# An adaLN transformer layer on eight cores: the front with ScalarE's diagonals, another load order and V products cut for transposes

**Trace summary.** How to read it: one execution, slowest core, us unless ns; L and a number is a source line. 1 busy time by engine, 2 the same in 40 slices (tenths; PEclk the granted TensorE clock), 3 DMA queues, 4 the chain that set the end, 5 groups by cost and what they waited for, 6 DMA issues and landing times.

```text
span 1493.8 us, 23836 instructions; the slowest of 8 cores (1471.6 to 1493.8 us)
## 1 busy us (share of the span) xinstructions
PE 1377.8 (92%) x8080; PEld 718.2 (48%) x8080; DVE 571.4 (38%) x974; ACT 539.9 (36%) x799; POOL 388.0 (26%) x540
## 2 busy tenths in 40 slices
PE   4499999999998887699989999999999999999996
PEld 3244323333332244344647557567566576486463
DVE  6453566656433388113222132232232232332322
ACT  0575878778777756110111202202111111111010
POOL 2452222222221256621231230221121221212221
PEclk9999999999999999799989999999999999999999
DMA  9830565564343397998968968967977788679682
GB/s 288 205 103 15 140 142 119 150 156 113 72 71 85 67 285 262 153 161 168 174 133 186 172 148 171 179 161 154 194 177 151 168 188 144 166 168 166 154 283 101
DMA packets 67427, 235.09 MB, mean 157 GB/s; under 512 B 12000, under 2 KB 12016, under 8 KB 66928
## 3 DMA queue, kind: packets, MB, share of 16 engines
q0 software_dynamic: 43088, 155.25, 54.6%
q1 hardware_dynamic: 19616, 65.73, 13.6%
q10 hardware_dynamic: 4608, 12.58, 2.5%
HBM read 327.88 MB, written 46.19 MB: 250 GB/s over the span
## 4 chain that ended last, share of the span: by engine, by line
PE 73%; DMA 10%; DVE 5%; ACT 5%; issue 4%; another core or an unknown queue 1%; POOL 1%; DVEq 0%; ACTq 0%; POOLq 0%; SPq 0%
PE S L700 35%; PE z L747 9%; PE ut L747 8%; PE ut L508 6%; PE S L567 5%; PE z L591 4%; PE z L596 3%; ACT PT L894 2%; DMA xw<-x 2%; DMA xt<-x 2%; DMA wqk<-wqk 1%; DMA y<-XR,il_s 1%; DMA wm<-wmod 1%; PE S L526 1%; ACT xn L832 1%
## 5 line engine op out<-in xcount | busy, mean ns | idle before, releaser
L700 PE MATMUL S<-XgT,ring 128*128 128x384 bf16 x2048 | 334.3, 326 | 6.5 <-DVE act L1235 2.9
L940 ACT ACTIVATE sil<-S 128x384 f32<-128x384 f32 (+2 forms) x240 | 109.2, 456 | 633.8 <-PE S L700 583.4
L1235 DVE TENSOR_TENSOR act<-sil,S 128x384 bf16<-128x384 f32 (+2 forms) x240 | 122.2, 510 | 422.8 <-PE S L700 390.8
L700 PEld LDWEIGHTS S<-XgT,ring 128*128 128x128 bf16 x2048 | 200.2, 98 | 138.9 <-issue 7.5
L700 PE MATMUL S<-Hb,shw 128*128 128x256 bf16 (+1 forms) x1792 | 231.1, 291 | 7.7 <-DVE act L1235 4.8
L894 ACT ACTIVATE PT<-S 128x1024 bf16<-128x1024 f32 x224 | 212.9, 1029 | 47.5 <-PE S L567 46.9
L700 PEld LDWEIGHTS S<-Hb,shw 128*128 128x128 bf16 x1792 | 175.7, 98 | 62.9 <-issue 18.1
L315 POOL DMA_DIRECT2D ring<-wrt x168 | 89.8, 538 | 393.5 <-PE S L700 337.7
L1349 POOL TENSOR_SCALAR_AFFINE_SELECT PT<-PT 128x256 bf16<-128x256 bf16 x128 | 67.8, 538 | 269.8 <-ACT PT L894 218.4
L567 PE MATMUL S<-Qb,Kb 64*128 64x512 bf16 (+3 forms) x640 | 115.0, 353 | 14.5 <-ACT PT L894 11.9
L508 PE MATMUL ut<-Hb,wqk 128*128 128x512 bf16 x512 | 122.5, 384 | 3.5 <-DMA wqk<-wqk 3.5
(11 more groups left out here) (111 smaller groups left out, 1274.0 us busy)
## 6 DMA issues: line engine op xcount, KB each, us to landing
ring<-wrt POOLq DMA_DIRECT2D x168, 512.0 KB, 6.9
wm<-wmod SPq DMA_DIRECT2D x32, 512.0 KB, 6.2
wbf<-wrt POOLq DMA_DIRECT2D x24, 512.0 KB, 5.8
shw<-wsh POOLq DMA_DIRECT2D x24, 512.0 KB, 13.4
ring<-wbf POOLq DMA_DIRECT2D x24, 512.0 KB, 6.6
wf<-wmod SPq DMA_DIRECT2D x16, 512.0 KB, 10.5
xt<-x ACTq DMA_DIRECT2D x16, 512.0 KB, 10.1
xw<-x SPq DMA_DIRECT2D x16, 512.0 KB, 5.6
```

What stands on the lines that cost most here:

```text
L700: mm = e.matmul(out, w[:, m * 1024 + dc * 128: m * 1024 + (dc + 1) * 128], rhs, start=(dc == 0), stop=(dc == DC - 1), skip_group_check=True)
L940: e.activation(sil[q % 2][:, 0:n], S2[q % 2][:, 0:n], AF.Silu).then_inc(a_sl, 1)
L1235: e.tensor_mul(act[:, a0 + ic * n:a0 + (ic + 1) * n], sil[q % 2][:, 0:n], S2[q % 2][:, 512:512 + n]).then_inc(v_act, 1)
```

**Timings so far.**

| what | value |
|---|---|
| time, median of 3 runs | 1496.51 us (1494.68 to 1500.39) |
| profiled execution, its own time | 1495.36 us |
| span of its slowest core, core 7 | 1493.8 us (other cores from 1471.6) |
| PE busy | 1377.8 us (92%) |
| ACT, DVE, POOL busy | 539.9, 571.4, 388.0 us |
| chain that ended last | PE 73%, DMA 10%, DVE 5%, ACT 5%, issue 4% |
| granted PE clock, mean of core 7 | 0.983 |

**Reference program.**

```python
mod = (silu(c) @ wmod).reshape(8, 6, 1, -1)
sa, ca, ga, sb, cb, gb = (mod[:, i] for i in range(6))
ga, gb = (sign(g) * maximum(abs(g), 0.25) for g in (ga, gb))   # sign(0) = 1
h = layernorm(x) * (1 + ca) + sa
k, q, v = (einsum('ihd,bpd->biph', W, h) for W in (W_K, W_Q, W_V))
attn = softmax(causal(q @ k.T) / 8)
x = x + ga * (attn @ v) @ W_O.T
h = layernorm(x) * (1 + cb) + sb
top_id = argmax(h @ gate_w); score = sigmoid(max(h @ gate_w))
shared = swiglu(h, sh_gate, sh_up, sh_down)
routed = swiglu(h * score, rt_gate[top_id], rt_up[top_id], rt_down[top_id])
x = x + gb * (shared + routed)
```

**Patch.** ACT makes the diagonals in place of DVE, and copies sa from PSUM after the tenth of them. The x loads go from ACT's queue to SyncE's (SP): tiles 0 and 1 after 13 modulation columns, tile 2 after 15, tiles 3 and 4 when the third quarter of the V weights has landed, tiles 5 and 6 when the fourth has, and the rest as their buffers come free. The V weights are asked for after 14 columns in place of 12 and have a semaphore for each quarter; the first V product waits quarter by quarter. The first Q and K weights are asked for by POOL in the turn of tile 2 in place of right after the V weights. ACT makes the rs of tile t right before it normalises tile t; before, it made that of t + 1 first. The copy of 1 + ca stands behind the normalisation of tile 0. The transposes of tile t + 1 stand inside the V product of tile t, after its first 6 of 8 steps for tile 0 and after 4 for the others; before, they stood ahead of it. ACT's copy of V stands ahead of its copy of the turned tile.

```diff
--- before.py
+++ after.py
@@ -253,7 +253,7 @@
         d_bc = [sem(f"d_bc{i}") for i in range(6)]
         ld_x = [sem(f"ld_x{i}") for i in range(NXT)]
         d_cast = sem("d_cast")
-        ld_wv = sem("ld_wv")
+        ld_wv = [sem(f"ld_wv{i}") for i in range(4)]
         ld_qk = [sem(f"ld_qk{i}") for i in range(2)]
         ld_xw = [sem(f"ld_xw{i}") for i in range(4)]
         st_xw = [sem(f"st_xw{i}") for i in range(4)]
@@ -272,8 +272,8 @@
             "a_ln", "a_rs", "g_nm", "a_nx", "v_mul", "g_h"))
         p_T, a_T, p_v, a_v, p_u, v_u, g_one, v_eps = (sem(n) for n in (
             "p_T", "a_T", "p_v", "a_v", "p_u", "v_u", "g_one", "v_eps"))
-        v_dg, p_bc, a_bc, g_ones = (sem(n) for n in (
-            "v_dg", "p_bc", "a_bc", "g_ones"))
+        a_dg, p_bc, a_bc, g_ones = (sem(n) for n in (
+            "a_dg", "p_bc", "a_bc", "g_ones"))
 
         p_s, a_exp, g_sel, p_pv, v_za, v_zb = (sem(n) for n in (
             "p_s", "a_exp", "g_sel", "p_pv", "v_za", "v_zb"))
@@ -383,9 +383,28 @@
                                 .rearrange("p o n -> p (o n)")
                                 ).then_inc(d_bc[v], 16)
 
+                def load_x(t):
+                    e.dma_start(xt[t % NXT][:],
+                                x_h.ap()[t * 128:(t + 1) * 128, :]
+                                ).then_inc(ld_x[t % NXT], 16)
+
                 e.dma_start(identb[:], identb_h.ap()).then_inc(d_id, 16)
                 for n in range(2 * DC):
                     load_wf(n)
+                e.wait_ge(v_mod, 13)
+                load_x(0)
+                load_x(1)
+                e.wait_ge(v_mod, 15)
+                load_x(2)
+                e.wait_ge(ld_wv[2], 16)
+                load_x(3)
+                load_x(4)
+                e.wait_ge(ld_wv[3], 16)
+                load_x(5)
+                load_x(6)
+                for t in range(NXT, NB):
+                    e.wait_ge(a_nx, t - NXT + 1)
+                    load_x(t)
 
                 e.wait_ge(p_v, NB // 2)
                 for dst, src in ((ustrict, ustrict_h), (onesb, onesb_h),
@@ -484,7 +503,7 @@
                 e.wait_ge(g_ones, 1)
                 for n in range(2 * DC):
                     v, c = n // DC, n % DC
-                    e.wait_ge(v_dg, n + 1)
+                    e.wait_ge(a_dg, n + 1)
                     for hf in range(2):
                         mm = e.matmul(
                             S2[v][:, hf * 512:(hf + 1) * 512]
@@ -513,15 +532,16 @@
                                       skip_group_check=True)
                     mm.then_inc(p_u, 1)
 
-                def project_v(t):
-                    if t == 0:
-                        e.wait_ge(ld_wv, 64)
-                    e.wait_ge(a_T, t + 1)
-                    if t < 2:
-                        e.wait_ge(a_bc, t + 1)
-                    else:
-                        e.wait_ge(a_v, t - 1)
-                    for dc in range(DC):
+                def project_v(t, dcs):
+                    if dcs[0] == 0:
+                        e.wait_ge(a_T, t + 1)
+                        if t < 2:
+                            e.wait_ge(a_bc, t + 1)
+                        else:
+                            e.wait_ge(a_v, t - 1)
+                    for dc in dcs:
+                        if t == 0 and dc % 2 == 0:
+                            e.wait_ge(ld_wv[dc // 2], 16)
                         for hf in range(2):
                             mm = e.matmul(
                                 S2[t % 2][:, hf * 512:(hf + 1) * 512],
@@ -530,9 +550,10 @@
                                    dc * D + (hf + 1) * 512],
                                 start=(dc == 0), stop=(dc == DC - 1),
                                 skip_group_check=True)
-                    mm.then_inc(p_v, 1)
-
-                for t in range(NB):
+                    if dcs[-1] == DC - 1:
+                        mm.then_inc(p_v, 1)
+
+                def turn_h(t):
                     e.wait_ge(g_h, t + 1)
                     if t >= 2:
                         e.wait_ge(a_T, t - 1)
@@ -543,14 +564,17 @@
                             .bitcast(BF16),
                             hb[t % 2][:, dc * 128:(dc + 1) * 128], identb[:])
                     tr.then_inc(p_T, 1)
-                    if t:
-                        project_v(t - 1)
-                    if t and t % 4 == 0:
-                        unit(2 * (t // 4 - 1))
-                        unit(2 * (t // 4 - 1) + 1)
-                project_v(NB - 1)
-                unit(6)
-                unit(7)
+
+                turn_h(0)
+                for t in range(NB):
+                    cut = 6 if t == 0 else 4
+                    project_v(t, range(0, cut))
+                    if t + 1 < NB:
+                        turn_h(t + 1)
+                    project_v(t, range(cut, DC))
+                    if t % 4 == 3:
+                        unit(2 * (t // 4))
+                        unit(2 * (t // 4) + 1)
 
 
                 def scores(i):
@@ -796,23 +820,18 @@
 
             @blk.scalar
             def _(e):
-                def load_x(t):
-                    e.dma_start(xt[t % NXT][:],
-                                x_h.ap()[t * 128:(t + 1) * 128, :]
-                                ).then_inc(ld_x[t % NXT], 16)
-
                 e.wait_ge(d_c, 16)
                 e.activation(c_bc[:], c_bc[:], AF.Silu).then_inc(a_sil, 1)
 
-                e.wait_ge(p_bc, DC)
-                e.copy(sa_bc[:], S2[0][:]).then_inc(a_bc, 1)
-                e.wait_ge(v_mod, 11)
-                for t in range(3):
-                    load_x(t)
-                e.wait_ge(p_bc, 2 * DC)
-                e.wait_ge(v_eps, 2)
-                e.activation(ca_bc[:], S2[1][:], AF.Identity, bias=onec[:]
-                             ).then_inc(a_bc, 1)
+                e.wait_ge(d_id, 16)
+                for n in range(2 * DC):
+                    e.wait_ge(v_mod, n + 1)
+                    if n >= 2:
+                        e.wait_ge(p_bc, n - 1)
+                    e.activation(diag[n % 2][:], identb[:], AF.Identity,
+                                 scale=modc[:, n:n + 1]).then_inc(a_dg, 1)
+                    if n == 9:
+                        e.copy(sa_bc[:], S2[0][:]).then_inc(a_bc, 1)
 
                 def spread_of(k):
 
@@ -851,30 +870,24 @@
                            ).then_inc(a_v, 1)
 
                 spread_of(0)
-                for t in range(NB):
-                    if t + 1 < NB:
-                        spread_of(t + 1)
+                normal(0, xt[0][:])
+                e.wait_ge(p_bc, 2 * DC)
+                e.wait_ge(v_eps, 2)
+                e.activation(ca_bc[:], S2[1][:], AF.Identity, bias=onec[:]
+                             ).then_inc(a_bc, 1)
+                for t in range(1, NB):
+                    spread_of(t)
                     normal(t, xt[t % NXT][:])
-                    if t == 0:
-                        load_x(3)
-                        load_x(4)
-                    if t == 1:
-                        load_x(5)
-                        load_x(6)
-                        e.wait_ge(a_nx, 1)
-                        load_x(7)
-                    if t and t + NXT < NB:
-                        e.wait_ge(a_nx, t + 1)
-                        load_x(t + NXT)
+                    if t >= 4:
+                        keep_v(t - 4)
                     if t >= 2:
                         keep_hT(t - 2)
-                    if t >= 4:
-                        keep_v(t - 4)
+                keep_v(NB - 4)
                 keep_hT(NB - 2)
-                keep_v(NB - 4)
+                keep_v(NB - 3)
                 keep_hT(NB - 1)
-                for t in range(NB - 3, NB):
-                    keep_v(t)
+                keep_v(NB - 2)
+                keep_v(NB - 1)
 
                 def turn_over(g):
 
@@ -1030,13 +1043,6 @@
 
                 for n in range(2 * DC):
                     modulate(n)
-                    if n == 0:
-                        e.wait_ge(d_id, 16)
-                    if n >= 2:
-                        e.wait_ge(p_bc, n - 1)
-                    e.wait_ge(v_mod, n + 1)
-                    e.tensor_scalar_mul(diag[n % 2][:], identb[:],
-                                        modc[:, n:n + 1]).then_inc(v_dg, 1)
                 for t in range(NB + 1):
                     if t < NB:
                         e.wait_ge(ld_x[t % NXT], 16 * (t // NXT + 1))
@@ -1292,12 +1298,11 @@
 
                 e.memset(Vb[:].rearrange("p (b w) -> p b w", w=VW)
                          [:, :, 64:128], 1.0).then_inc(g_one, 1)
-                e.wait_ge(v_mod, 12)
+                e.wait_ge(v_mod, 14)
                 for i in range(4):
                     e.dma_start(wv[:, i * 2048:(i + 1) * 2048],
                                 wv_h.ap()[:, i * 2048:(i + 1) * 2048]
-                                ).then_inc(ld_wv, 16)
-                load_qk(0)
+                                ).then_inc(ld_wv[i], 16)
```

(2 more changed lines are left out.)

**Effect.** The kernel needs nearly the same time, 0.26% less.

| kernel | median us | against before, 95% interval |
|---|---|---|
| before | 1494.82 (20 runs) | |
| changed | 1490.87 (20 runs) | 0.9974 (0.9962 to 0.9986) |

What follows compares the result with a forecast made beforehand. The prediction took PE, once it has work, to bound the first 140 us, so the front costs the wait before the first V product; starting that 12 us earlier gave 1496.5 less 12, 1484.5, predicted as 1485 us, between 1479 and 1492.

Steps and rivals of the forecast that it cites:

- ACT no longer waits for tile 3 before it normalises tile 2: ACT's order in the front: normalising tile 2 needs only tile 2's x, at 45.10 us before, not tile 3's at 52.79.
- The modulation is done 4 us sooner, and the statistics of tile 2 start at about 41 us: DVE in the front: without diagonals (0.3 us per column) and competing loads, the last column, at 34.06 before, finishes 4 us sooner.
- From the statistics to the first product it is 5.2 us, as it was, so the product starts at 46: Front: tile 3's old 5.2 us from statistics to product, applied to tile 2, starts the first V product 12 us earlier.
- The later x tiles come about in time: Loads in the front: x tiles after tile 2, held until V weights land, arrive about when needed; no cost counted.
- its case for the other side: Front loads: V weights fill DMA, tiles 3 to 6 come late, PE waits, ACT's order costs: 1498 us; no separate chance.
- PE's block from the first product to attention moves forward as a whole, 81.6 us: PE from first V product (58.02) to first exponential (139.64): almost all matmuls, so its 81.6 us shift earlier unchanged.
- The later stages move with the front: Stages from attention on, PE for 73% of the chain: they start earlier by what the front gains, 12 us.
- Quarters cost nothing, transposes inside products save under 1 us: V products in the front: quarter waits add nothing to the first product's 6.35 us; moved transposes save under 1 us.

**Why the prediction was wrong.**

The measured outcome is 3.9 us less (1494.82 to 1490.87, ratio 0.9974), where 12 were forecast. The front, up to ACT's first exponential of attention, became 5.2 us shorter (133.9 us after the start of the span instead of 139.1, means of the eight cores of one execution each).

What was gained needs ACT's new order: making rs of a tile right before its normalisation, no longer one tile ahead, took the first V product off tile 3's x. With that order alone undone the first exponential came at 139.1 us, as in the kernel before, and the time was the same as before (ratio 1.0003).

What was not gained has one main cause, the late x tiles. The DMA engines are full up to 60 us before the change and 70 after, and tile 3's x, now held until the third quarter of the V weights has landed, arrives no earlier (statistics at 52.9 us, 53.1 before). The second V product waits for it, and on some cores the third waits for tile 4. So the first V product moved by 8.9 us and the first exponential by only 5.2. With tiles 3 to 6 not loaded at all the first exponential came 3.7 us earlier than in the changed kernel; with the hold alone dropped, 2.8 us.

Point by point:

- *ACT no longer waits for tile 3 before it normalises tile 2.* Right in mechanism, and the step without which there is no gain. The first V product moved from 58.4 to 49.5 us.
- *The modulation is done 4 us sooner, and the statistics of tile 2 start at about 41 us.* The first step that failed. The forecast took DVE's diagonals for the limit. With them on ACT, DVE waited for the modulation weights instead, 0.15 to 0.73 us ahead of each of the ninth to fourteenth columns. The last column started at 32.39 us instead of 34.06 on the profiled cores. Even that was lost again: DVE then waited 2.08 us for x of tile 0, now asked for later, and its statistics started at 35.7 instead of 35.6. Tile 2's began at 43.4, 2.4 us later than forecast. They stand in DVE's program behind tile 0's multiplication by 1 + ca (42.23), for which DVE waited 3.44 us.
- *From the statistics to the first product it is 5.2 us, as it was, so the product starts at 46.* Mis-sized: it started at 49.5. Taking the way of tile 3 from the old order left out a chain that had been hidden behind the wait for x: tile 0 has to get its rs, its normalisation, the row 1 + ca (copied by ACT at 40.97), DVE's product (42.23), and POOL's sum (43.61), and only behind that sum does POOL make the mean term of tile 2, for which ACT waits 1.67 us. From the statistics of tile 2 it was 6.4 us (49.81 less 43.38). These 3.5 us are a real part of the gap between 12 us and what came, but with the late x tiles in place they decided nothing: with the first product moved 1.8 us earlier by two changes of ACT's order, the first exponential came no earlier (135.3 us) and the time was 0.9967 of before.
- *The later x tiles come about in time.* The step that decided the miss. The hold puts tile 3 behind three quarters of the V weights, the third of which lands at 48.20 us; tile 3's statistics follow at 53.17, and the second product at 58.55, after a wait of 2.83 us. The forecast gave this a place only as its case for the other side.
- *PE's block from the first product to attention moves forward as a whole, 81.6 us.* It did not. From the first product to the first exponential it took 80.6 us before and 84.4 in the changed kernel, as means of the cores. With tiles 3 to 6 not loaded it took 80.5 us, and with the hold alone dropped 81.3, so the late tiles are what stretched it. (The 81.6 us end at ACT's row at 139.64, 0.92 us behind the first exponential of that core.)
- *The later stages move with the front.* As far as can be seen, most of it. The changed kernel and six variants of it gained -0.1 to 8.9 us at the first exponential and -0.4 to 8.2 us in time, and each interval of the time holds the front's gain (5.2 in 2.1 to 5.7 for the changed kernel). But in six of the seven the time's gain is the smaller one, by 0.3 to 2.9 us, so a loss of about 1 us behind the front may be real; it is not settled.
- *Quarters cost nothing, transposes inside products save under 1 us.* The two were not tried alone. All parts other than ACT's order together gave nothing while that order was the old one.

Of the 12 us forecast, then, 3.1 are missing at the first product's start (8.9 in place of 12), 3.7 were lost between it and the first exponential to the late tiles, and 1.3 behind the front, within the noise. The time of 1490.87 us lies in the range of 1479 to 1492, but the gain is a third of the one forecast, and within 0.5%, where the forecast put 0.8 on more.

On the load side the Trainium skill, "DMA: Bandwidth & Descriptors", section "Issuing engines are not separate DMA queues", says that DMAs started by different engines run on the same 16 DMA engines and interleave. The runs agree: with the hold dropped, tile 3's x, asked for by SyncE, came 4.3 us earlier, and the last quarter of the V weights, asked for by POOL, took 21.9 us from being asked for to landing instead of 17.2.

**What to carry to other kernels.**

When a stretch of the front has its DMA engines full, price a new order by when the bytes land: add up what is asked for ahead of each tile, and forecast the consumer of every tile, not only the first one. Moving the first product earlier pays only if the second one's data come earlier as well. Holding loads back to favour others is not free: here the hold on x cost 2.8 us at the first exponential. And look in an in-order engine's program for copies that stand behind work on a later tile: without taking one such dependence away the diagonals on ACT, the other queue, the quarters and the moved transposes were together worth nothing.

**What the runs showed of the hardware that was not expected.**

DVE's multiplication of two SBUF tiles waits when it starts while POOL's addition runs. The same instruction in the kernel before and after (first two rows before, last two after):

```profile
66.06 1.23 DVE L1018 TENSOR_TENSOR xn<-xn,ca_bc 128x1024 f32<-128x1024 f32 x1 [1.97 <-ACT xn L832]
...
67.50 2.35 POOL L1312 TENSOR_TENSOR hb<-xn,sa_bc 128x1024 bf16<-128x1024 f32 x1 [2.10 <-DVE xn L1018]
```

```profile
63.75 2.36 POOL L1317 TENSOR_TENSOR hb<-xn,sa_bc 128x1024 bf16<-128x1024 f32 x1
...
65.28 1.91 DVE L1031 TENSOR_TENSOR xn<-xn,ca_bc 128x1024 f32<-128x1024 f32 x1 [0.59 <-ACT xn L851]
```

Before, POOL's sum followed the multiplication, which took 1.23 us. After, the multiplication starts 0.83 us before POOL's sum ends (63.75 and 2.36 is 66.11) and takes 1.91 us, 0.68 longer, while the sum keeps its 2.36. It ends at 67.19, 1.08 us after the sum. That holds throughout: from 40 to 70 us, on all cores of the eight profiled kernels, 181 multiplications started during POOL's sum, and all ended 1.07 to 1.19 us after it, however much they overlapped; the 225 others took 1.20 to 1.23 us. So the multiplication does not run slowly beside the sum, it hardly starts until the sum is done. In the other direction, POOL's mean term of tile 2, 0.26 to 0.28 us where it met no multiplication, took 1.22 us from 45.95 on, and ended at 47.17, 0.13 us after DVE's multiplication at 47.04. All 176 mean terms that started during a multiplication ended 0.12 to 0.19 us after it. The Trainium skill, "SBUF — State Buffer", section "Who interferes with whom", says that a DVE instruction with two SBUF inputs contends with a GpSimd one that reads SBUF, and calls the hold on their shared ports an exclusive lock. The traces agree in both directions. ACT's normalisation of tile 2, and so the first V product, stood behind that mean term of 1.22 us, so by an estimate from these rows the lock cost the first product about 1 us on this core. No run kept the new order and took the overlap away, so what it costs the kernel is open.
